# The output bias added to x on GpSimd in the first phase, and the sum passed through DRAM to the first MoE

## The diff under test

GpSimd adds the bias to each batch of x in place, after ScalarE has normalised it, two batches behind its own power operation. SyncE stores the sum to a new DRAM tensor; the next load into that place waits until the store has landed. The bias is loaded early. In the first MoE `xr` is loaded from the new tensor, the separate bias addition is gone, and the addition of `xr` is done in two halves, in tiles 1 and 3 of each round; the four statistics move to tiles 0, 2, 4 and 5. ScalarE and VectorE wait for all the stores before they write again over that memory.

```diff
-    x_h = x_in.rearrange("b (u t p) d -> (b u) p t d", p=P, t=4)
+    xb = nc.dram_tensor("x_and_bias", [NB, S, D], f32).ap()
+    xb_v = xb.rearrange("b (t p) d -> b p t d", p=P)
+    x_h = xb.rearrange("b (u t p) d -> (b u) p t d", p=P, t=4)
...
+                def biased_out(b):
+                    sp.wait_ge(sem("x_biased"), b + 1)
+                    sp.dma_start(xb_v[b], xl(b)).then_inc(sem("biased_out"), 16)
+
                 def rows_in(b):
                     if b >= 4:
-                        sp.wait_ge(sem("xn_done"), 2 * (b - 3))
+                        biased_out(b - 4)
+                        sp.wait_ge(sem("biased_out"), 16 * (b - 3))
                     sp.dma_start(xl(b), x_v[b]).then_inc(sem(f"x_in{b % 4}"), 16)

                 for b in range(2):
                     rows_in(b)
+                sp.dma_start(bo[:, :], bout_in.partition_broadcast(P)).then_inc(sem("bo_in"), 16)
...
                 for b in range(NB - 4, NB):
+                    biased_out(b)
                     turned_out(b)
...
-                sp.dma_start(bo[:, :], bout_in.partition_broadcast(P)).then_inc(sem("shared_in"), 16)
...
+                sp.wait_ge(sem("biased_out"), 16 * NB)
                 sp.dma_start(xr[:, :, :], x_h[0]).then_inc(sem("xr_in"), 16)
...
+            def add_bias(b):
+                pool.wait_ge(sem("xn_done"), 2 * (b + 1))
+                nc.gpsimd.tensor_tensor(xl(b), xl(b), bo[:, :].unsqueeze(1).broadcast_to([P, TB, D]), ALU.add).then_inc(sem("x_biased"), 1)
+
+            pool.wait_ge(sem("bo_in"), 16)
             for b in range(NB):
                 pool.wait_ge(sem("ln0_var"), b + 1)
                 nc.gpsimd.tensor_tensor(rstd[:, b % 4, :], vare[:, b % 4, :], half_neg[:, :], ALU.pow).then_inc(sem("ln0_rstd"), 1)
+                if b >= 2:
+                    add_bias(b - 2)
+            for b in range(NB - 2, NB):
+                add_bias(b)
...
+            act.wait_ge(sem("biased_out"), 16 * NB)
...
+                dve.wait_ge(sem("biased_out"), 16 * NB)
                 c.run(v.tensor_tensor(q8[:, :, :], iq[:, :].unsqueeze(2).broadcast_to(qe), ends[:, :].unsqueeze(1).broadcast_to(qe), ALU.is_ge))
...
             def z_norm(n, a):
                 i = ds(n, 1)
-                if a == 0:
+                def add(rows, what):
+                    z.run(v.tensor_tensor(xn[:, ds(n * 4 + rows, 2), 0:D], xn[:, ds(n * 4 + rows, 2), 0:D], what, ALU.add))
+                def stat(j):
+                    z.mark(v.bn_stats(zst[:, j, :], yb[:, ds(n * 4 + j, 1), :].rearrange("p o d -> p (o d)")))
+                if a in (0, 2, 4):
+                    stat(a // 2)
+                elif a == 1:
                     dve.wait_ge(sem("xr_in"), n * 16 + 16)
-                    z.run(v.tensor_tensor(xn[:, ds(n * 4, 4), 0:D], xr[:, :, :], xn[:, ds(n * 4, 4), 0:D], ALU.add))
+                    add(0, xr[:, 0:2, :])
+                elif a == 3:
+                    add(2, xr[:, 2:4, :])
                     dve.sem_inc(sem("xr_sum"), 1)
-                elif a < 5:
-                    z.mark(v.bn_stats(zst[:, a - 1, :], yb[:, ds(n * 4 + (a - 1), 1), :].rearrange("p o d -> p (o d)")))
-                if a == 2:
-                    z.run(v.tensor_tensor(xn[:, ds(n * 4, 4), 0:D], xn[:, ds(n * 4, 4), 0:D], bo[:, :].unsqueeze(1).broadcast_to([P, 4, D]), ALU.add))
                 elif a == 5:
+                    stat(3)
                     z.settle()
```

More of the change, by code:

```diff
@@ L143, in bass_ssm_moe_then_attention_moe @@
         yb = sb("yb", [P, NT, D])
+        cV = ExitStack()
+        bo = sb("bo", [P, D], f32, cV)
+        cV.close()
         vq1 = sb("vq1", [P, E * CT])
@@ L159, in bass_ssm_moe_then_attention_moe @@
         sdn = sb("sdn", [P, D], f32, cX)
-        bo = sb("bo", [P, D], f32, cX)
+        sb("bgap", [P, D], f32, cX)
         cW = ExitStack()
@@ L1339, in end_att @@
                     ins.then_inc(sem("att_ps"), 1)
-            pe.wait_ge(sem("shared_in"), 64)
+            pe.wait_ge(sem("shared_in"), 48)
             pe.wait_ge(sem("ey"), Q0)
@@ L1794, in _ @@
                 expert0(q, q, 0)
-            dve.wait_ge(sem("shared_in"), 64)
+            dve.wait_ge(sem("shared_in"), 48)
             with dve.Fori(1, Q0 // 8) as t:
```

## The computation

```python
x = L0_attn_x                                   # 8 x 1024 x 256, float32
xn = layernorm(x)
# _L0_attn_ref(xn): scan over the sequence -> y
y = gelu(layernorm(y, ln_w, ln_b))
attn = xn + (y @ W_out.T + b_out)
x = x + attn + moe0(xn)                         # x + xn + b_out is what the change touches
xn = layernorm(x)
x = x + linear_attention(xn) + moe1(xn)
```

## The kernel as it stood

| What | Value |
|---|---|
| Time, median of 3 runs | 1622.24 us (1617.41 to 1627.28) |
| The profiled execution, its own time | 1617.73 us |
| Its span in the trace | 1616.1 us, mean granted TensorE clock 0.955 |
| 0 to 80 us: TensorE, VectorE, GpSimd busy; DMA share | 57.83, 49.03, 16.32 us; 0.71 |
| 323 to 541 us: TensorE, VectorE, GpSimd busy; DMA share | 213.47, 155.23, 143.25 us; 0.56 |
| Addition of x (L1774) and of the bias (L1779) on VectorE, mean of one | 1216 and 1209 ns |
| Store of the turned rows (256 KB each), from issue to landing | 2.7 us |

### One profiled run, no edit

One profiled execution on the slowest core, in us unless ns is written; L12 is line 12 of the kernel. 1 busy time (PEld: TensorE's weight loads), 2 busy tenths in 40 slices (PEclk: granted clock), 3 DMA queues, 4 the chain that ended last, 5 costly groups with the idle time before them and its releaser, 6 DMA issues. The chain is left out here.

```text
span 1616.1 us, 34700 instructions
## 1 busy us (share of the span) xinstructions
PE 1472.0 (91%) x11398; PEld 1256.0 (78%) x11399; DVE 1023.0 (63%) x2541; ACT 627.7 (39%) x1445; POOL 848.7 (53%) x782
## 2 busy tenths in 40 slices
PE   6798899999999988888539999999999999999996
PEld 5687888777777756666429889899988989988995
DVE  5674022377776576678755866758676775866663
ACT  4855012356666656656412322222322332232231
POOL 2127776366666506657744645445563554546432
PEclk9999589999999999989759999999999999999998
DMA  7724579755555435549363223132322323233210
GB/s 193 240 79 155 163 209 279 221 187 182 178 175 188 154 134 191 195 147 260 132 232 108 79 86 114 53 95 75 109 85 62 96 70 112 85 96 105 66 46 34
DMA packets 168830, 221.02 MB, mean 137 GB/s; under 512 B 30308, under 2 KB 126636, under 8 KB 168704
## 3 DMA queue, kind: packets, MB, share of 16 engines
q1 hardware_dynamic: 128912, 118.62, 25.5%
q0 software_dynamic: 35680, 100.41, 17.8%
q10 hardware_dynamic: 4112, 0.26, 0.2%
HBM read 133.14 MB, written 87.84 MB: 137 GB/s over the span
## 5 line engine op out<-in xcount | busy, mean ns | idle before, releaser
L974 ACT ACTIVATE hf<-bank,b1c 128x512 f32<-128x512 f32 x256 | 176.3, 689 | 543.0 <-PE bank L1391 454.2
L1404 PE MATMUL bank<-w2h,hTh 128*128 128x256 f32 x1024 | 292.3, 285 | 0.0
L1404 PE MATMUL bank<-w2h,hTl 128*128 128x256 f32 x1024 | 289.7, 283 | 0.0
L1404 PE MATMUL bank<-w2l,hTh 128*128 128x256 f32 x1024 | 289.7, 283 | 0.0
L680 POOL DMA_INDIRECT out_dram<-fp,idxu x128 | 131.5, 1028 | 221.4 <-DVEq L2011 184.3
L1995 DVE TENSOR_TENSOR hTl<-hf,hTh 128x512 fp32r<-128x512 f32 x256 | 235.7, 921 | 8.8
L672 POOL DMA_INDIRECT fp<-out_dram,idxu x128 | 135.4, 1058 | 174.0 <-DVEq L1985 85.5
L1391 PE MATMUL bank<-fTh,w1h 128*128 128x512 f32 x512 | 206.0, 402 | 9.2 <-issue 5.4
L1391 PE MATMUL bank<-fTl,w1h 128*128 128x512 f32 x512 | 203.3, 397 | 0.0
L1391 PE MATMUL bank<-fTh,w1l 128*128 128x512 f32 x512 | 202.6, 396 | 0.0
L587 POOL DMA_INDIRECT expert_rows<-ey,eidx x136 | 143.7, 1057 | 105.5 <-DVE ey L1767 68.9
(11 more groups left out here) (298 smaller groups left out, 2655.1 us busy)
## 6 DMA issues: line engine op xcount, KB each, us to landing
er<-dispatched SPq DMA_DIRECT2D x34, 518.0 KB
fr<-dispatched SPq DMA_DIRECT2D x32, 518.0 KB, 4.1
th<-conv_kernels SPq DMA_DIRECT2D x32, 512.0 KB, 6.8
yl<-expert_rows SPq DMA_DIRECT2D x16, 1024.0 KB, 7.8
wr<-in_L_ffn_w_dram POOLq DMA_DIRECT2D x14, 1024.0 KB, 5.8
turned_rows<-xt SPq DMA_DIRECT2D x32, 256.0 KB, 2.7
xr<-in_L_attn_x_dram SPq DMA_DIRECT2D x16, 512.0 KB
out_dram<-yb SPq DMA_DIRECT2D x8, 1024.0 KB, 7.6
```

The lines of the kernel that those rows point to most:

```text
L974: nc.scalar.activation(hf[:, j % 2, :], bank[2 + j % 2][:, :], ACT.Relu, bias=b1c[:, ds(e, 1), j]).then_inc(sem("hf"), 1)
L1404: last = nc.tensor.matmul(o, x, y[r][:, j, :], start=(j == 0 and i == 0 and a % 2 == 0), stop=(j == HK - 1 and i == 2), skip_group_check=True)
```

## A guess before measuring

The prediction took the first phase's wait for sum, store and load to delay the last batch and everything behind it. Old time 1622 us, plus 21 us of delay, less 8 us won in the first MoE: 1635 us, between 1620 and 1650.

## Measured

Run time went up by 5.8%.

The changed kernel takes 1718.98 us (median of 10 runs, 1709.02 to 1725.72), the kernel before 1624.66 us on the same chip: 94 us more, a ratio of 1.0578 with a 95% interval from 1.0548 to 1.0607. The profiled execution took 1718.41 us, its span is 1716.7 us, its mean granted clock 0.925.

The account below looks back on a forecast made before the run.

Parts of the forecast that it names:

- Its sign: Whole kernel: the change makes it slower; slower by over 0.5% was given a chance of 0.67.
- 11 us won at most, 8 taken: First MoE: one addition dropped, one halved, gives back at most 0.46 + 0.24 us in each of 16 rounds.
- the two late tile starts: First MoE: VectorE's whole additions of bias and x delay TensorE's tile starts to 2.08 and 1.86 us, from 1.62.
- 21 us late: First phase: batch 6 is 19 us late, batch 7 about 20, turned rows may add 2; the delay reaches the end.
- its chain: First phase: load waits for GpSimd's power and sum, then the store; batch 4 at 49.7 us, batch 6 at 73.6.
- the prediction's terms: First phase, load of batch 4: GpSimd's power ends at 31.05 us, then a sum of 4.7 and a store of 7.6.
- 49.7: First phase: time in us when batch 4 lands, 9 us after its statistics began before, at 40.78 us.
- may add 2 us: First phase: delay from the turned rows' stores, queued behind the bias stores.
- GpSimd's sum: First phase: adding the bias to a batch of 128x2048 takes GpSimd 4.7 us.
- The bias store: First phase: storing a 1 MB batch with bias takes 7.6 us before its place can be loaded again.
- The way to the other side: Stores land in about 3 us, engines catch up between batches: some 5 us delay against 11 won, 1616 us.

## Review

### Why the prediction was wrong

It forecast 1635 us, 13 us more than before, and 94 us more were measured. Its sign was right; its sum missed in both stages. By the timed runs, each taken as its distance to the kernel before, the 94 us are 70 us of late loads in the first MoE and 33 us of the first phase, less 9 us of the gain that was meant.

**The first MoE: 11 us won at most, 8 taken. This step failed, and it is the main cause of the outcome.** The prediction let the MoE stage get only faster, by one dropped addition and one in halves, and put nothing for a wait. The gain itself was right, in size and in kind: the MoE part alone, with the reload of x put behind the next load of rows and the bias left out, made the kernel 9 us faster (1611.33 against 1620.33 us), and the two late tile starts that the forecast had counted on, at distances of 1.86 and 2.08 us instead of 1.62, were gone. What the prediction did not follow is the signal that moved along with the addition. The release tells SyncE that the buffer of x may be loaded again. VectorE gave it in tile 0 of a round; with the addition in halves it does so in tile 3, and VectorE works about three tiles behind TensorE's turns. SyncE issues its loads in program order and stands at that signal's wait, and the load of the next expert rows comes behind it. So that load, whose place had been free for about 6 us, goes out 1.7 us before TensorE needs it (6.4 us in the kernel before) and takes 5.3 us: TensorE waits 50.4 us in 15 waits, and its granted clock in the stage falls from 1.00 to 0.91, which adds 23 us to its busy time. Two runs from opposite sides show it. With only the order of the two loads exchanged, the changed kernel took 1644.52 us instead of 1718.98 us, and the waits were gone; with only the signal moved to tile 3, the kernel before took 1690.04 us (one run), 70 us more. The Trainium skill states where such a wait happens in "DMA: Bandwidth & Descriptors", Anatomy of one DMA — SWDGE (gpsimd) path: a semaphore wait happens on the issuing sequencer before dispatch, and DMA engines do not wait. The trace agrees: the reload went out 0.2 us after the release, the rows 1.0 us behind the reload.

**The first phase: the forecast had 21 us late. This term was too small as well, though its chain was real.** Measured were 33 us by times (1644.52 us against 1611.33 us, two kernels with the same first MoE, with and without the change in the first phase) and 42 us between the two traces. The forecast let a batch of x be loaded only when the batch four before it, in the same place, had been through GpSimd's power and sum and its store. This chain, with the load and the statistics, was put at 23.9 us for two batches, and 24.5 us were read with the turned rows' stores moved ahead of the bias stores; in the changed kernel itself the statistics of batches 4 and 6 begin 28.1 us apart. The load of batch 4 went out at 43.48 us, where the prediction's terms give 43.4. That is in part luck, as the power before it ended 2.9 us later than in the kernel before and the store was shorter than its term. But the statistics of batch 4 began at 55.69 us and not at 49.7. Two costs beside the chain were missed.

- The forecast said that the turned rows, queued behind the bias stores, "may add 2 us". The ring of turned rows holds four pairs of tiles, which is one batch. The next batch is turned only when the last one's stores have landed, and these stood behind SyncE's wait for the bias store: ScalarE and VectorE waited 31.6 and 34.3 us for them. One of these waits, 8.50 us of VectorE, ended at 51.27 us, ahead of the statistics of batch 4 in its order. Putting these stores first took the kernel to 1706.98 us, 12 us less by the medians and 8 us by the distances to the kernel before, and 11 us off the stage.
- GpSimd's sum was costed as GpSimd's time alone. VectorE's shift, which reads two operands from SBUF, did not end before the sum ended when the two overlapped: 4.47 us instead of 0.17 us. With the bias stores gone and the turned rows first, letting the sum begin only behind the shift took the kernel from 1706.47 to 1689.80 us, and the shift was 0.17 us again. The Trainium skill states the rule in "SBUF — State Buffer", SBUF: two separate sides: VectorE with two SBUF inputs and GpSimd take a shared port pair as an exclusive lock for a whole instruction. The trace agrees: the ends of sum and shift are 0.03 us apart. In the changed kernel itself fewer shifts were caught (three of eight lasted 0.9 to 4.5 us); with the turned rows first it was six of eight, 3.7 to 4.5 us each. So one cause hid behind the other, and they do not simply add up; what the overlap costs in the changed kernel itself was not measured.

**The bias store**, forecast at 7.6 us, was sized by another store, and too high for the changed kernel, whose bias stores landed in 4.5 to 5.1 us; with the turned rows' stores ahead of them they took 6.5 to 7.2 us. Leaving them out, with the turned rows first, made no difference in the timed runs (1706.98 and 1706.47 us); the 7.3 us that the first phase gained in that trace were lost in later stages, and why was not tried.

**The way to the other side** (stores of 3 us, engines that catch up between batches, 1616 us) did not come: the stores took 4.5 us or more, and even a first phase that cost nothing would have left the 70 us of the first MoE. With neither the bias stores nor the overlap, and the turned rows first, the first phase was nearly that of before: the last power came at 69.05 us, against 65.32, 70.71 and 72.50 us in three traces of kernels with the first phase of before, and the kernel took 69 us more than before, where the late loads less the gain account for 61. That leaves some 8 us, an estimate from these distances.

### What to carry to other kernels

When an operation moves, follow every signal that moves with it to the queue that waits for it, and list what stands behind that wait: an in-order queue makes a late release of an unimportant buffer a late load of an important one. Put the load that has the least slack ahead of any wait that it does not need, and count a ring's places in the units of the loop that fills it. Before work goes to GpSimd, look for VectorE instructions with two SBUF operands that would fall within it, however small they are: the shift here had 0.17 us of work and ended only with the 4.5 us sum.

### What the runs showed of the hardware

- A shift of 128x8 on VectorE lasted until the end of the 128x2048 GpSimd addition that it overlapped (4.47 us for 0.17 us of work), while a copy out of PSUM in the overlap kept its time: in the same run one of 128x448 took 0.62 us at 41.42 us, inside a sum that ran from 40.64 to 45.16 us, and 0.62 us at 29.11 us, outside any sum. GpSimd's sum itself was not slowed: 4.51 to 4.54 us in that run, 4.51 to 4.56 us where the sum waited for the shift.
- A short idle time of TensorE costs more than itself. Around its wait of 3.60 us up to 471.59 us the granted clock went from 1.00 (468 to 471 us) to 0.57 (471 to 475 us), close to the lower of the clock's two levels (1.2 and 2.4 GHz), and four matmul instructions of the gate and up projections took 1.87 us instead of 1.03:

```profile
473.14 1.87 PE L1225 MATMUL bank<-wgu,eT 128*128 x4
475.61 1.03 PE L1225 MATMUL bank<-wgu,eT 128*128 x4
```

Over the stage this was 23 us of busy time on top of 50 us of waits.
- The same 256 KB store landed in 2.7 us (median) in the first phase of before, in 6.5 us beside the 1 MB bias stores of the change, in 5.2 us with the turned rows' stores ahead of these, and in 2.3 us where the bias stores were left out as well and the 1 MB loads stayed.
